# A LoRA residual layer: the first LoRA products placed later, adapter numbers read at other times, orders redone, fillers

### What is the reference?

```python
result = jnp.einsum('bsd,od->bso', x, base_weight) + base_bias
A = lora_A_w[adapter_ids]
Bw = lora_B_w[adapter_ids]
h = jnp.einsum('bsd,brd->bsr', x, A)
result = result + jnp.einsum('bsr,bor->bso', h, Bw)
return x + result
```

### What was edited?

- TensorE runs 18 filler products of 512 columns, of a tile s1 set to 1.0, into prod[0], once x is first turned. The two single panels of 128 columns at the start become one group of 256, like the others.
- lora(0, 0) and lora(0, 1) move behind the second right half of pair 1, and pair 1 waits for xh of each tile by itself.
- SyncE loads x of pair 1 ahead of the bias rows; adapter numbers of pairs 2 and 3 are read ahead of other transfers, A and B are loaded apart, and the adapters of pair 4 are loaded ahead of write_b(3).
- On ScalarE and VectorE the orders of B, x, h, tables and low parts of pairs 0 to 3 are redone; GpSimd's first difference waits for t3.

```diff
@@ -19,6 +19,7 @@
 TINY = 2.0 ** -12
 PLAIN = 3
 WBUFS = 4
+FILLERS = 18
 ALU = mybir.AluOpType
 F32 = mybir.dt.float32
 F32R = mybir.dt.float32r
@@ -311,51 +313,60 @@
             for g in range(2, NW // 2):
                 load_w(sp, GROUP_ORDER[g])
             sp.wait_ge(ids_step, 4)
-            load_adapters(0, 0, True)
-            load_adapters(0, 1, True)
+            chosen = [[adapters(0, t) for t in range(2)]]
+            for t in range(2):
+                load_a(0, t, chosen[0][t], True)
+            for t in range(2):
+                load_b(0, t, chosen[0][t], True)
+            load_x(1, 0)
+            load_x(1, 1)
             sp.wait_ge(bias_split, 2)
             for t in range(2):
                 for half in range(2):
                     sp.dma_start(b_moving[3 * Q + half:3 * Q + half + 1, t, :].bitcast(F32),
                                  bias_parts[:, half, :].bitcast(F32)).then_inc(bias_moved, 16)
-            load_x(1, 0)
-            load_x(1, 1)
-            chosen = [adapters(1, t) for t in range(2)]
-            load_a(1, 0, chosen[0])
-            load_a(1, 1, chosen[1])
+            chosen.append([adapters(1, t) for t in range(2)])
+            load_a(1, 0, chosen[1][0])
+            load_a(1, 1, chosen[1][1])
             sp.wait_ge(bias_moved, 64)
             write_b(0, 0, True)
             write_b(0, 1, True)
-            load_b(1, 0, chosen[0])
-            load_b(1, 1, chosen[1])
+            load_b(1, 0, chosen[1][0])
+            load_b(1, 1, chosen[1][1])
             read_b(0, 0, True)
             read_b(0, 1, True)
             load_x(2, 0)
             load_x(2, 1)
+            chosen.append([adapters(2, t) for t in range(2)])
+            load_a(2, 0, chosen[2][0])
+            load_a(2, 1, chosen[2][1])
             write_b(1, 0)
             write_b(1, 1)
+            load_b(2, 0, chosen[2][0])
+            load_b(2, 1, chosen[2][1])
             read_b(1, 0)
             read_b(1, 1)
             store(0, 0, 0)
             store(0, 0, 1)
-            load_adapters(2, 0)
-            load_adapters(2, 1)
             load_x(3, 0)
             load_x(3, 1)
+            chosen.append([adapters(3, t) for t in range(2)])
             store(1, 1, 0)
             store(1, 1, 1)
+            load_a(3, 0, chosen[3][0])
+            load_a(3, 1, chosen[3][1])
             write_b(2, 0)
             write_b(2, 1)
-            load_adapters(3, 0)
-            load_adapters(3, 1)
+            load_b(3, 0, chosen[3][0])
+            load_b(3, 1, chosen[3][1])
             read_b(2, 0)
             read_b(2, 1)
             load_x(4, 0)
             load_x(4, 1)
+            load_adapters(4, 0)
+            load_adapters(4, 1)
             write_b(3, 0)
             write_b(3, 1)
-            load_adapters(4, 0)
-            load_adapters(4, 1)
             store(2, 0, 0)
             store(2, 0, 1)
 
@@ -451,6 +462,7 @@
                 nc.gpsimd.tensor_tensor(s4[:, :, :], xl[:, 0].bitcast(F32), s2[:, :, :].bitcast(F32),
                                         ALU.subtract).then_inc(s4_ready, 1)
 
+            pool.wait_ge(t3_ready, 2)
             difference(PLAIN, PLAIN % 2, None)
             fourth(PLAIN, False)
 
@@ -541,24 +553,24 @@
             high_a(0, 1, True)
             high_w(6)
             high_w(7)
+            keep_h_low(0, 0)
+            high_b(0, 0, True)
+            high_b(0, 1, True)
+            high_x(1, 1, 0, False)
+            high_x(1, 1, 1, False)
             act.wait_ge(own_ready, 5)
             act.wait_ge(ones_set, 1)
-            keep_h_low(0, 0)
             high_h(0, 0)
-            high_x(1, 1, 0, False)
-            high_b(0, 0, True)
-            high_b(0, 1, True)
+            keep_h_low(0, 1)
             spread_rest(0, 0)
-            high_x(1, 1, 1, False)
-            keep_h_low(0, 1)
             high_h(0, 1)
             spread_rest(0, 1)
             high_a(1, 0)
             high_a(1, 1)
+            high_b(1, 0)
+            high_b(1, 1)
             keep_first(0, 0)
             keep_second(0, 0)
-            high_b(1, 0)
-            high_b(1, 1)
             high_x(2, 0, 0)
             high_x(2, 0, 1)
             keep_h_low(1, 0)
@@ -677,30 +689,16 @@
                     multiply(main[t][:, 0:g.main], xh[:, b, t, k, :], wl1[:, k, g.main_cols[t]])
                 return low
 
-            def one_panel(n):
-
-                pe.wait_ge(w_high_ready, n + 1)
-                for k in range(KT):
-                    multiply(right[0][:, P * n:P * n + P], xh[:, 0, 0, k, :],
-                             wh[:, k, H2_AT + P * n:H2_AT + P * n + P], first=n == 0 and k == 0)
-                pe.wait_ge(xl_ready, 1)
-                for k in range(KT):
-                    multiply(right[0][:, P * n:P * n + P], xl[:, 0, k, :], wh[:, k, H2_AT + P * n:H2_AT + P * n + P])
-
             def right_group(t, g):
 
                 cols = slice(2 * P * g, 2 * P * g + 2 * P)
                 high = slice(H2_AT + cols.start, H2_AT + cols.stop)
-                if t == 0 and g == 0:
-                    for n in range(2):
-                        one_panel(n)
-                else:
-                    pe.wait_ge(w_high_ready, 2 * g + 2)
-                    for k in range(KT):
-                        multiply(right[t][:, cols], xh[:, 0, t, k, :], wh[:, k, high], first=g == 0 and k == 0)
-                    pe.wait_ge(xl_ready, t + 1)
-                    for k in range(KT):
-                        multiply(right[t][:, cols], xl[:, t, k, :], wh[:, k, high])
+                pe.wait_ge(w_high_ready, 2 * g + 2)
+                for k in range(KT):
+                    multiply(right[t][:, cols], xh[:, 0, t, k, :], wh[:, k, high], first=g == 0 and k == 0)
+                pe.wait_ge(xl_ready, t + 1)
+                for k in range(KT):
+                    multiply(right[t][:, cols], xl[:, t, k, :], wh[:, k, high])
                 pe.wait_ge(w_ready, 2 * g + 2)
                 for k in range(KT):
                     mm = multiply(right[t][:, cols], xh[:, 0, t, k, :], wl2[:, k, cols])
@@ -719,18 +717,17 @@
                 for k in range(KT):
                     multiply(right_bank(p, t)[:, :], xl[:, t, k, :], wh[:, k, H2_AT:H2_AT + HALF])
 
-            def plain_pair(p, b, at_right):
-
-                pe.wait_ge(xh_ready, 2 * p + 2)
-                if p > 1:
-                    pe.wait_ge(first_ready, p - 1)
-                    pe.wait_ge(second_ready, p - 1)
-                plain_right_high(p, b, 0)
-                at_right(0)
-                plain_right_low(p, 0)
-                at_right(1)
-                plain_right_high(p, b, 1)
-                plain_right_low(p, 1)
+            def plain_pair(p, b, after_right_high, after_right):
+
+                for t in range(2):
+                    pe.wait_ge(xh_ready, 2 * p + t + 1)
+                    if p > 1:
+                        pe.wait_ge((first_ready, second_ready)[t], p - 1)
+                    plain_right_high(p, b, t)
+                    if t == 1:
+                        after_right_high()
+                    plain_right_low(p, t)
+                after_right()
                 plain_edge(p, b, 0)
                 plain_edge(p, b, 1)
                 plain_main(p, b, 0).then_inc(xl_used[0], 1)
@@ -738,6 +735,10 @@
                 plain_main(p, b, 1).then_inc(xl_used[1], 1)
                 lora(p, 1)
 
+            pe.wait_ge(s1_filled, 1)
+            pe.wait_ge(x_is_turned, 1)
+            for _ in range(FILLERS):
+                multiply(prod[0][:, :], s1[:, 0, :], s1[:, 0:HALF // P, :], first=True, last=True)
             pe.wait_ge(xh_ready, 1)
             right_group(0, 0)
             pe.wait_ge(xh_ready, 2)
@@ -748,8 +749,8 @@
             plain_edge(0, 0, 0)
             plain_main(0, 0, 0, 8).then_inc(xl_used[0], 1)
             plain_edge(0, 0, 1).then_inc(xl_used[1], 1)
-            plain_pair(1, 1, lambda t: lora(0, t))
-            plain_pair(2, 0, lambda t: None)
+            plain_pair(1, 1, lambda: lora(0, 0), lambda: lora(0, 1))
+            plain_pair(2, 0, lambda: None, lambda: None)
 
             def product(bank, stationary, moving):
                 for k in range(KT):
@@ -944,6 +945,7 @@
                 nc.vector.tensor_tensor(t4[:, chunks[c], Q:Q + HALF], wh[:, chunks[c], left_half].bitcast(F32),
                                         t2[:, chunks[c]].bitcast(F32), ALU.subtract).then_inc(t4_ready, 1)
 
+            nc.vector.memset(s1[:, :, :].bitcast(F32), 1.0).then_inc(s1_filled, 1)
             turn_x(0, 0, True)
             turn_w(0)
             low_x(0, 0, 0, True)
@@ -971,24 +973,24 @@
             turn_w(7)
             low_w(6)
             low_w(7)
-            turn_x(1, 0)
-            turn_h(0, 0)
             turn_b(0, 0, True)
             turn_b(0, 1, True)
+            turn_x(1, 0)
+            turn_x(1, 1)
+            low_b(0, 0, True)
+            low_b(0, 1, True)
+            turn_h(0, 0)
```

(29 more changed lines are left out.)

### What did one profiled run look like?

How to read it: one execution, slowest core, us unless ns; L and a number is a source line. 1 busy time by engine, 2 the same in 40 slices (tenths; PEclk the granted TensorE clock), 3 DMA queues, 4 the chain that set the end, 5 groups by cost and what they waited for, 6 DMA issues and landing times.

```text
span 742.4 us, 14666 instructions
## 1 busy us (share of the span) xinstructions
PE 718.5 (97%) x4168; PEld 644.8 (87%) x4168; DVE 551.1 (74%) x1013; ACT 356.2 (48%) x1175; POOL 156.6 (21%) x111
## 2 busy tenths in 40 slices
PE   3999996999999999999999999999999999999997
PEld 3979985999888899988899988889998889999886
DVE  4988857778877777887777887777788777788752
ACT  3366445454455545445545445554544554544543
POOL 5300221212222121222121222212122212122210
PEclk9999998999999999999999999999999999999999
DMA  9756647566765556666556576555767655666431
GB/s 205 168 182 190 194 145 218 164 183 173 204 194 171 166 151 193 188 199 184 171 158 178 174 205 195 171 167 148 198 184 200 185 169 161 175 176 203 144 128 57
DMA packets 124006, 130.33 MB, mean 176 GB/s; under 512 B 13393, under 2 KB 107602, under 8 KB 123986
## 3 DMA queue, kind: packets, MB, share of 16 engines
q1 hardware_dynamic: 123986, 130.10, 61.6%
HBM read 79.70 MB, written 50.33 MB: 175 GB/s over the span
## 4 chain that ended last, share of the span: by engine, by line
PE 90%; DVE 3%; ACT 2%; SPq 2%; DMA 1%; issue 1%; POOL 0%; DVEq 0%; ACTq 0%
PE prod L618 28%; PE right L618 26%; PE main L618 18%; PE edge L618 17%; ACT h_stat L500 1%; DVE t L939 1%; DMA w_raw<-in_L_cond_base_weight 1%; DMA b_raw<-in_L_cond_lora_B_w 0%; DVE s L847 0%; SPq L271 0%; SPq L262 0%; DMA b_moving<-b_bounce 0%; SPq L246 0%; DVE s L841 0%; DVE xl L832 0%
## 5 line engine op out<-in xcount | busy, mean ns | idle before, releaser
L618 PE MATMUL prod<-t,s 128*128 128x512 f32 x696 | 162.7, 389 | 0.0
L618 PEld LDWEIGHTS prod<-t,s 128*128 128x128 f32 x696 | 130.6, 188 | 27.5 <-DVE res L1046 0.4
L451 POOL TENSOR_TENSOR s<-xl,s 128x1024 fp32r<-128x1024 f32 x29 | 69.7, 2404 | 399.9 <-PE right L618 388.9
L618 PE MATMUL right<-wh,xh 128*128 128x512 f32 (+2 forms) x520 | 122.5, 388 | 11.6 <-ACT wh L513 11.6
L618 PEld LDWEIGHTS right<-wh,xh 128*128 128x128 f32 x520 | 96.1, 194 | 28.7 <-issue 11.6
L500 ACT CAST h_stat<-h_high 32x32 fp32r<-32x32 f32 x512 | 110.4, 216 | 7.2
L442 POOL TENSOR_TENSOR s<-xh 128x1024 fp32r<-128x1024 f32 x29 | 71.1, 2453 | 146.6 <-PE prod L618 93.7
L490 ACT COPY h_low<-edge 128x32 f32<-128x32 f32 x64 | 11.8, 185 | 145.5 <-PE edge L618 145.1
L823 DVE STREAM_TRANSPOSE x_turned<-x_raw 128x1024 f32<-128x1024 f32 x64 | 75.7, 1218 | 5.3 <-DMA x_raw<-in_x 5.3
L618 PE MATMUL edge<-wh,xh 128*128 128x288 f32 (+1 forms) x512 | 78.9, 296 | 0.0
L470 ACT CAST xh<-x_turned 128x1024 fp32r<-128x1024 f32 x64 | 67.4, 1053 | 21.7 <-DVE x_turned L823 19.5
(11 more groups left out here) (87 smaller groups left out, 1061.3 us busy)
## 6 DMA issues: line engine op xcount, KB each, us to landing
x_raw<-in_x SPq DMA_DIRECT2D x256, 128.0 KB, 3.3
out<-res SPq DMA_DIRECT2D x64, 512.0 KB, 3.0
b_moving<-b_bounce SPq DMA_DIRECT2D x192, 128.0 KB, 3.1
b_bounce<-b_split SPq DMA_DIRECT2D x64, 256.0 KB, 2.3
a_raw<-in_L_cond_lora_A_w SPq DMA_DIRECT2D x128, 64.0 KB
b_raw<-in_L_cond_lora_B_w SPq DMA_DIRECT2D x128, 64.0 KB, 1.9
w_raw<-in_L_cond_base_weight SPq DMA_DIRECT2D x16, 128.0 KB, 3.9
w_raw<-in_L_cond_base_weight SPq DMA_DIRECT2D x8, 256.0 KB, 8.2
```

The costliest lines, as they stand in the source:

```text
L451: nc.gpsimd.tensor_tensor(s4[:, :, :], xl[:, 0].bitcast(F32), s2[:, :, :].bitcast(F32), ALU.subtract).then_inc(s4_ready, 1)
L618: return nc.tensor.matmul(bank, stationary, moving, start=first, stop=last, skip_group_check=True)
```

### What were the times without the change?

| what | us |
|---|---|
| time of the launch, median of 3 | 743.91 |
| the profiled execution's own time | 744.22 |
| its span in the trace | 742.4 |
| TensorE (PE) busy | 718.5 (97%) |
| VectorE (DVE) busy | 551.1 (74%) |
| ScalarE (ACT) busy | 356.2 (48%) |
| GpSimd (POOL) busy | 156.6 (21%) |
| TensorE's wait ahead of its first product | 11.62 |
| first turn of x on VectorE: start, duration | 5.28, 1.25 |
| second panel's high part on ScalarE (w_high_ready 2): start, duration | 13.55, 1.04 |

### Faster or slower?

The kernel now needs 1.5% less time.

The kernel after takes 732.78 us (median of 4 runs, 732.60 to 733.09) against 743.60 us of the kernel before beside it; the ratio is 0.9854, 95% interval 0.9837 to 0.9871. That is 10.8 us less, where 9.6 us were forecast. The profiled execution spans 730.8 us instead of 742.4.

A forecast was written before the change was run, and what follows sets the result against it. The prediction took TensorE, busy 97% of the span, to bound the kernel. It summed 743.9 - 3.7 (start) - 5.65 (gap) - 1.5 (slow clock) + 1.3 (new wait) = 734.3 us, range 731 to 738.

The forecast's parts named there:

- The gap in the loop's first pass: Loop's first pass: adapter loads ahead of B's bounce end TensorE's 5.65 us wait and about 1.5 us of slow clock.
- The start: Kernel's start, up to the second pair: it starts at 40.3 us instead of 44.0, 3.7 us won, 1.35 us xh wait included.
- The new wait of 1.3 us for the sum into res: VectorE, pair 3: one 1.2 us operation more ahead of the sum makes TensorE wait about 1.3 us for its bank.

### Why the sum came near and two of its steps did not

The kernel went from 743.6 to 732.78 us, 10.8 us less. The main cause is where the transfers of pair 4's adapters stand on SyncE: ahead of the write of B of pair 3 instead of behind it. With that move alone the kernel before took 736.17 us (735.00 to 738.21), 7.3 us less. Two smaller causes lie in the order of the other engines' work.

**The gap in the loop's first pass: right.** The forecast was that VectorE's wait for adapter rows (3.42 us for one of them) delays h and leaves TensorE standing for 5.65 us, with about 1.5 us of slow clock behind it; together 7.15 us. The move alone gave 7.3. In the changed kernel with only this move undone VectorE waited 3.50 us again, TensorE stood 2.07 us, its clock fell to the lower level once more, and the time was 736.89 us, 4.1 us more. The two numbers differ because the other orders make B of pair 3 ready earlier, and with it the transfers that stand behind its write: the first adapter rows of pair 4 were issued at 92.86 us there, at 99.24 us in the kernel before. Either part covers some of the gap, so their shares don't simply add.

**The start: the size looked right, its cause was wrong.** The forecast was 3.7 us from fillers that raise the clock early, from a single first group and from an early x of pair 1. At pair 1's start 4.39 us were seen, and at pair 2's 3.39. But without the fillers the time was 732.75 us, and with the first group in two panels again as well it was 732.78 us: neither is worth anything. Three things were missed in that step.
- The 12 us of low clock in the kernel before are not fixed. Without fillers, with products of 256 columns from the beginning, the clock rose 4.1 us after the first; and where the fillers had raised it already, TensorE waited for the second tile of x in that stretch, 0.46 and 0.41 us.
- A gain at the head of pair 1 isn't a gain at its end. lora(1, 0) waits for h of pair 1, which VectorE and ScalarE make between the tables: with pair 1 starting at 39.65 us TensorE waited 1.34 us there, at 41.02 us only 0.16, and pair 2 started at 66.21 and 66.40 us. ScalarE was done with that h at 62.2 and 62.4 us.
- The 44.04 us at which pair 1 started before are those of one execution. With the same code up to there, the profiled execution of another kernel (the one with only the adapters of pair 4 moved) started pair 1 at 42.63 us.

What remains are the new orders of x, B and h of pair 1, with the first LoRA products behind them: between two executions whose first products and clock agree (the changed kernel without fillers and with two panels, and the kernel before with only the adapters moved), pair 2 came 1.63 us earlier by them, at 66.40 instead of 68.03 us. So the term of 3.7 us was too large by about 2 us. The fillers put alone into the kernel before brought nothing (743.93 us), since TensorE then waited 2.8 us for that x.

**The new wait of 1.3 us for the sum into res: wrong.** The forecast counted one operation of 1.2 us more ahead of that sum on VectorE, as the low parts of pair 3's x move behind B. But in the kernel before both of them stood ahead of the sum (99.04 us) already, as its VectorE timeline shows:

```profile
90.70 1.22 DVE L832 TENSOR_TENSOR xl<-x_turned,xh 128x1024 fp32r<-128x1024 f32 x1
...
94.94 1.21 DVE L832 TENSOR_TENSOR xl<-x_turned,xh 128x1024 fp32r<-128x1024 f32 x1
```

They only change places with the low parts of A and B; nothing is added ahead of the sum. It began at 94.78 us in the changed kernel, and TensorE did not wait for it. Passed over was one line of the change: GpSimd's first difference waits until t3 is made. It had run beside VectorE's second sum, which took 3.30 us so and takes 1.23 us now. With that line alone taken out of the changed kernel, waits of 0.57 and 0.92 us appeared on TensorE, the second for this very sum, and the time was 734.56 us, 1.8 us more.

So the sum that the runs bear out is about 7.3 us (adapters), 1.6 us (order of x, B and h at pair 1) and 1.8 us (VectorE freed of GpSimd): 10.7 of the 10.8 us measured. The pieces come from different kernels, and so this agreement is an estimate, not a proof; the four runs behind the 7.3 us lie up to 3.2 us apart, and a wait of 1.1 us in pair 4, seen with the adapters moved alone and gone in the changed kernel, is in none of the pieces. That the forecast of 734.3 us came near is in part luck: the gain at the start was about 2 us too large, while a wait of 1.3 us did not come and a gain of 1.8 us had been passed over. The placing of lora(0, 0) and lora(0, 1) was not undone alone.

### What carries over to other kernels?

On a queue that issues in order, ask of each transfer what it stands behind: eight small loads behind a write that waited for a late result cost 7.3 of 744 us, although SyncE itself had nothing to issue for 4.6 us ahead of that write. Follow a gain at the start to the next place where engines meet before it is booked: fillers or a merged group brought pair 1 forward by 1.37 us, and the next wait took nearly all of it back. Where TensorE waits for VectorE's chain, look at what GpSimd does at the same time: one difference of its own, moved out of the way of a sum, was worth 1.8 us here, though GpSimd was busy for only 21% of the span.

### What did the runs show of the hardware?

- **VectorE and GpSimd hold each other up.** A sum of 128x1024 fp32 with two inputs from SBUF took 3.30 us on VectorE beside a difference on GpSimd (3.43 us), and 1.23 us by itself (GpSimd 2.40). Beginning with VectorE's first sum, which kept its 1.23 us, the three operations took from 74.15 to 78.7 us, nearly the 4.9 us of one after the other (1.23 + 1.23 + 2.40). The Trainium skill (GPSIMD Engine Reference, 1. Specifications) names the SBUF interfaces of GpSimd as shared with VectorE, with contention for VectorE instructions that have two SBUF inputs; the trace agrees, by 2.07 us for one sum.
- **A gap of 2.07 us was enough for a fall of the clock behind it.** It was granted 0.88 in the two microseconds that followed and 0.50 in the next two, while TensorE was already busy again; the slow products cost about 1.8 us, nearly as much as the gap.
- **The first rise is not in the granted-clock column.** It reads 1.00 over the first 30 us of the kernel before, while from 20.30 us on eight products of 256 columns began 1.70 us apart, that is 0.213 us each, as at 1.2 GHz; later 0.12 us each, as at 2.4. The rise is read from the products' distance. It came 11.9 us after the first product in the kernel before, 10.3 us after it in another execution with the same start (both with 32 products of 128 columns first), and 4.1 us after it with 256 columns from the beginning. The Trainium skill (TensorE: Matmul & The Clock Gate, Part 1: The HAM clock gate) says that the slow start varies from run to run of one kernel; the first two numbers, from the same code up to there, differ in that way.
- **Products of 128 columns cost as much as those of 256** in this type: 0.213 us each at the low rate (1.70 us for eight, in both shapes), and still 0.11 us at the high one, against 0.12 us for 256 (where the fillers were put alone into the kernel before).
